# Attention over the slices regrouped by pairs of heads, with bf16 filler matmuls at six waits of TensorE

### What does this kernel compute?

```python
def gnn(x, adj, W, b):                      # one message-passing layer over 50000 nodes, 12500 edges
    neigh_mean = segment_sum(x[src], dst) / maximum(deg, 1)
    out = relu(concatenate([x, neigh_mean]) @ W + b)
    return out / maximum(norm(out), EPS)

def ffn(x, ...):                            # H=8 heads of D=64, G=64 slices, DIM=256
    fx_mid = (x @ W_fx + b_fx) by heads;  x_mid = (x @ W_x + b_x) by heads
    slice_weights = softmax((x_mid @ W_slice + b_slice) / temp)      # per node, head
    slice_norm = slice_weights.sum(over nodes)
    slice_token = einsum('bhnc,bhng->bhgc', fx_mid, slice_weights) / (slice_norm + 1e-05)
    q, k, v = slice_token @ W_q, slice_token @ W_k, slice_token @ W_v
    attn = softmax(einsum('bhgc,bhkc->bhgk', q, k) * SCALE)
    out_slice = einsum('bhgk,bhkc->bhgc', attn, v)
    out_x = einsum('bhgc,bhng->bhnc', out_slice, slice_weights)
    return out_x by nodes @ W_out + b_out

x = x + gnn(layernorm(x), edges, ...)
x = x + ffn(layernorm(x), ...)
```

### What does the change do?

The norms of the slices come from one matmul that spreads them over 64 partitions, and the reciprocal is taken of the spread 64 x 512 tile. The values are made transposed by one matmul with W_v twice side by side, laid out by pairs of heads, and multiplied with W_out (vw) ahead of the attention weights; the attention weights, transposed two heads at a time, then multiply vw and give M directly. Some copies move from VectorE to ScalarE, with the first split of slice weights on ScalarE ahead of the exponential. At six places TensorE executes bf16 matmuls of 256 columns (idle_work) whose result nobody reads: five at the start, four after the tokens, after the values, after vw and after the transposes, and eight after MH1, ahead of the wait for the last ML.

```diff
--- before.py
+++ after.py
@@ -126,7 +126,7 @@
         WfxA = sb("WfxA", [P, KC, HG])
         wq = sb("wq", [HD, HD])
         wk = sb("wk", [HD, HD])
-        wv = sb("wv", [HD, HD])
+        wv = sb("wv", [HD, 2, HD])
         wo = sb("wo", [P, HC, D])
         last_row = sb("last_row", [P, 1])
         fill = sb("fill", [P, TILES, D])
@@ -289,7 +289,8 @@
                     sp.dma_start(wfx_mid[:, :], W_fx[P:P + 1].rearrange("a n -> (a n)").partition_broadcast(P)).then_inc(late, 16)
                     sp.dma_start(wq[:, :], W_q).then_inc(late, 16)
                     sp.dma_start(wk[:, :], W_k).then_inc(late, 16)
-                    sp.dma_start(wv[:, :], W_v).then_inc(late, 16)
+                    sp.dma_start(wv[:, 0, :], W_v).then_inc(late, 16)
+                    sp.dma_start(wv[:, 1, :], W_v).then_inc(late, 16)
                     sp.dma_start(wo[:, :, :], W_out.rearrange("(k p) n -> p k n", p=P)).then_inc(late, 16)
 
                 sp.wait_ge(fill_ready, 4)
...
...
@@ -1150,20 +1151,19 @@
         MLH = sb("MLH", [P, HC, 2 * D], F32R)
         with ExitStack() as stage:
             zt = sb("zt", [P, KC, HG], stack=stage)
-            norm_c = sb("norm_c", [P, HC], stack=stage)
-            norm_r = sb("norm_r", [P, HC], stack=stage)
+            norm_c = sb("norm_c", [HD, HG], stack=stage)
             norm_b = sb("norm_b", [HD, HG], stack=stage)
             tokT = sb("tokT", [HD, HG], stack=stage)
             qT = sb("qT", [HD, HG], stack=stage)
             kT = sb("kT", [HD, HG], stack=stage)
-            val = sb("val", [HD, HC, 2, 2, HD], stack=stage)
+            val = sb("val", [P, HC, 2, SLICES], stack=stage)
             amax = sb("amax", [HD, HEADS], stack=stage)
             att = sb("att", [HD, HG], stack=stage)
             asum = sb("asum", [HD, HEADS], stack=stage)
             arec = sb("arec", [HD, HEADS], stack=stage)
             attn = sb("attn", [HD, HG], stack=stage)
-            attT = sb("attT", [HD, HG], stack=stage)
-            o2 = sb("o2", [P, HC, P], stack=stage)
+            attT = sb("attT", [P, HC, 2, SLICES], stack=stage)
+            vw = sb("vw", [P, HC, D], stack=stage)
             M = sb("M", [P, HC, D], stack=stage)
             wTg = sb("wTg", [P, SLOTS2, TILES * HG], stack=stage)
             x1g = sb("x1g", [P, SLOTS2, TILES * D], stack=stage)
@@ -1179,9 +1179,10 @@
             def steps_of(names):
                 return {name: i + 1 for i, name in enumerate(names.split())}
 
-            T = steps_of("norm_turned norm_spread tokens q k val scores att_turned o M0 M1")
-            V = steps_of("zt1 norm_c norm_r tokT qT val_even val_odd amax att_shift asum arec attn attT o2 M0 MH0 ML0 M1 MH1 ML1")
-            S = steps_of("zt0 norm_b kT att_exp")
+            T = steps_of("norm_spread tokens q k val scores vw0 vw1 att_turned M0 M1")
+            V = steps_of("zt1 norm_c norm_b tokT qT amax att_shift asum arec attn attT_even attT_odd "
+                         "M0 M1 ML0 ML1")
+            S = steps_of("zt0 kT val_even val_odd att_exp vw0 vw1 MH0 MH1")
 
             w_in = [sem(f"w_in{i}") for i in range(SLOTS2)]
             high = sem("wTH_ready")
@@ -1203,13 +1204,18 @@
             def by_tile(ap):
                 return ap.rearrange("p (t d) -> p t d", d=D)
 
+            def by_pair(ap):
+                return ap.rearrange("p (c g) -> p c g", c=HC)
+
             def of_parity(ap, odd):
                 return ap.rearrange("p (c a d) -> p c a d", c=HC, a=2)[:, :, odd, :]
 
             @block.gpsimd
             def _(pool):
-                pool.memset(val[:, :, 0, 1, :], 0.0).then_inc(cleared, 1)
-                pool.memset(val[:, :, 1, 0, :], 0.0).then_inc(cleared, 1)
+                pool.memset(val[0:HD, :, 1, :], 0.0).then_inc(cleared, 1)
+                pool.memset(val[HD:P, :, 0, :], 0.0).then_inc(cleared, 1)
+                pool.memset(attT[0:HD, :, 1, :], 0.0).then_inc(cleared, 1)
+                pool.memset(attT[HD:P, :, 0, :], 0.0).then_inc(cleared, 1)
 
             @block.tensor
             def _(pe):
@@ -1219,49 +1225,55 @@
                                          start=(k == 0), stop=(k == KC - 1))
                     return last
 
+                def idle_work(to, count):
+
+                    for _ in range(count):
+                        pe.matmul(to[:, 0:D], ones_bf[:, :], bias_z[:, :], start=True, stop=True)
+
+                idle_work(bank[0], 5)
                 pe.wait_ge(by_vector, V["zt1"])
-                for c in range(HC):
-                    last = pe.matmul(bank[0][:, c:c + 1], zt[:, 1, c * P:(c + 1) * P], last_row[:, :],
-                                     start=True, stop=True)
-                last.then_inc(by_tensor, 1)
+                pe.matmul(bank[2][0:HD, :], last_row[:, 0:1].to_broadcast([P, HD]), zt[:, 1, :],
+                          start=True, stop=True).then_inc(by_tensor, 1)
                 pe.wait_ge(by_scalar, S["zt0"])
-                for h in range(HEADS // 2):
-                    tokens(h)
-                pe.wait_ge(by_vector, V["norm_r"])
-                for c in range(HC):
-                    last = pe.matmul(bank[2][0:HD, c * P:(c + 1) * P], norm_r[:, c:c + 1].to_broadcast([P, HD]),
-                                     ident[:, :], start=True, stop=True)
-                last.then_inc(by_tensor, 1)
-                for h in range(HEADS // 2, HEADS):
+                for h in range(HEADS):
                     last = tokens(h)
                 last.then_inc(by_tensor, 1)
+                idle_work(bank[0], 4)
                 pe.wait_ge(by_vector, V["tokT"])
                 pe.matmul(bank[3][0:HD, :], wq[:, :], tokT[:, :], start=True, stop=True).then_inc(by_tensor, 1)
                 pe.matmul(bank[4][0:HD, :], wk[:, :], tokT[:, :], start=True, stop=True).then_inc(by_tensor, 1)
-                for h in range(HEADS):
-                    last = pe.matmul(bank[5][0:HD, hs(h)], tokT[:, hs(h)], wv[:, :], start=True, stop=True)
-                last.then_inc(by_tensor, 1)
+                pe.matmul(bank[5][:, :], wv[:, :, :].rearrange("p a d -> p (a d)"), tokT[:, :], start=True,
+                          stop=True).then_inc(by_tensor, 1)
+                idle_work(bank[0], 4)
                 pe.wait_ge(by_vector, V["qT"])
                 pe.wait_ge(by_scalar, S["kT"])
                 for h in range(HEADS):
                     last = pe.matmul(bank[0][0:HD, hs(h)], qT[:, hs(h)], kT[:, hs(h)], start=True, stop=True)
                 last.then_inc(by_tensor, 1)
-                pe.wait_ge(by_vector, V["attn"])
-                for h in range(HEADS):
-                    last = pe.transpose(bank[1][0:HD, hs(h)], attn[:, hs(h)], ident[0:HD, 0:HD])
-                last.then_inc(by_tensor, 1)
-                pe.wait_ge(cleared, 2)
-                pe.wait_ge(by_vector, V["attT"])
-                for h in range(HEADS):
-                    last = pe.matmul(bank[2][:, hs(h)], val[:, h // 2, h % 2].rearrange("p a d -> p (a d)"),
-                                     attT[:, hs(h)], start=True, stop=True)
-                last.then_inc(by_tensor, 1)
-                pe.wait_ge(by_vector, V["o2"])
+                pe.wait_ge(cleared, 4)
+                pe.wait_ge(by_scalar, S["val_odd"])
                 for c in range(HC):
-                    last = pe.matmul(bank[6 + c // 2][:, (c % 2) * D:(c % 2 + 1) * D], o2[:, c, :], wo[:, c, :],
-                                     start=True, stop=True)
+                    to = bank[6 + c // 2][:, (c % 2) * D:(c % 2 + 1) * D]
+                    last = pe.matmul(to, val[:, c].rearrange("p a g -> p (a g)"), wo[:, c, :], start=True, stop=True)
                     if c % 2:
                         last.then_inc(by_tensor, 1)
+                idle_work(bank[3], 4)
+                pe.wait_ge(by_vector, V["attn"])
+                for c in range(HC):
+                    last = pe.transpose(bank[1][:, c * SLICES:(c + 1) * SLICES], attn[:, c * P:(c + 1) * P],
+                                        ident[0:HD, 0:HD])
+                last.then_inc(by_tensor, 1)
+                idle_work(bank[3], 4)
+                pe.wait_ge(by_vector, V["attT_odd"])
+                for c in range(HC):
+                    if c % 2 == 0:
+                        pe.wait_ge(by_scalar, S[f"vw{c // 2}"])
+                    last = pe.matmul(bank[2 + c // 2][:, (c % 2) * D:(c % 2 + 1) * D],
+                                     attT[:, c].rearrange("p a g -> p (a g)"), vw[:, c, :], start=True, stop=True)
+                    if c % 2:
+                        last.then_inc(by_tensor, 1)
+                pe.wait_ge(by_scalar, S["MH1"])
+                idle_work(bank[0], 8)
                 pe.wait_ge(by_vector, V["ML1"])
 
                 def step(turn, j):
@@ -1291,18 +1303,15 @@
                                     ALU.subtract).then_inc(low, 1)
 
                 v.tensor_copy(zt[:, 1, :], bank[7][:, :]).then_inc(by_vector, 1)
```

(57 more changed lines are left out.)

### What did one profiled run look like?

The page is one execution under the profiler, slowest core; times in us unless marked ns, Lnnn a source line. Parts: engine busy times, 40 slices in busy tenths (PEclk is TensorE's granted clock), DMA queues, the critical chain, the costliest instruction groups (busy, mean ns, idle before and its releaser), DMA issues. The chain is left out here.

```text
span 2673.3 us, 55042 instructions
## 1 busy us (share of the span) xinstructions
PE 2552.8 (95%) x14793; PEld 2191.0 (82%) x14793; DVE 2330.9 (87%) x4861; ACT 1866.0 (70%) x3638; POOL 1911.4 (72%) x1651
## 2 busy tenths in 40 slices
PE   6888769999999999999999999999999899999999
PEld 5666658888888888888888888888887688888888
DVE  5666479999999999999999999999998488888888
ACT  2444468888888888888888888888887233333332
POOL 4888659999999999999999999999999100000000
PEclk8999989999999999999999999999999899999999
DMA  7994234344343343343443443433432599999996
GB/s 252 344 354 152 73 127 158 143 157 151 140 156 152 146 157 144 146 157 144 154 155 141 151 155 143 157 149 141 157 145 96 225 366 375 374 375 375 378 372 258
DMA packets 152302, 541.14 MB, mean 202 GB/s; under 512 B 18527, under 2 KB 20011, under 8 KB 152254
## 3 DMA queue, kind: packets, MB, share of 16 engines
q1 hardware_dynamic: 141388, 515.48, 50.7%
q0 software_dynamic: 9408, 24.25, 3.0%
q10 hardware_dynamic: 1458, 0.84, 0.1%
HBM read 272.39 MB, written 269.57 MB: 203 GB/s over the span
## 5 line engine op out<-in xcount | busy, mean ns | idle before, releaser
L1278 PE MATMUL banks<-MLH,wTH 128*128 128x512 f32 x1568 | 550.5, 394 | 2.4 <-DVE MLH L1333 2.4
L884 POOL TENSOR_TENSOR wL<-w,wH 128x1024 fp32r<-128x1024 f32 x196 | 471.3, 2405 | 2.8 <-ACT wH L1022 2.7
L1370 ACT ACTIVATE wTH<-wTg 128x2048 fp32r<-128x2048 f32 x98 | 187.7, 1916 | 367.7 <-PE banks L1279 367.7
L1279 PE MATMUL banks<-MLH,wTL 128*128 128x256 f32 x1568 | 438.2, 279 | 0.0
L899 POOL TENSOR_TENSOR w<-e,erec 128x1024 f32<-128x1024 f32 x196 | 374.6, 1911 | 0.3 <-DVE erec L979 0.3
L1278 PEld LDWEIGHTS banks<-MLH,wTH 128*128 128x128 f32 x1568 | 294.5, 188 | 73.1 <-DVE MLH L1333 2.9
L1072 PE MATMUL banks<-CL,yTH 128*128 128x512 f32 x784 | 325.1, 415 | 4.1 <-DVE yTL L984 4.0
L1090 PE MATMUL banks<-wL,yH 128*128 128x512 f32 (+1 forms) x784 | 326.2, 416 | 2.7 <-POOL wL L884 2.7
L1092 PE MATMUL banks<-wH,yL 128*128 128x512 f32 (+1 forms) x784 | 312.0, 398 | 0.0
L1094 PE MATMUL banks<-wH,yH 128*128 128x512 f32 (+1 forms) x784 | 309.5, 395 | 0.0
L1073 PE MATMUL banks<-CH,yTL 128*128 128x512 f32 x784 | 309.1, 394 | 0.0
(11 more groups left out here) (212 smaller groups left out, 6920.7 us busy)
## 6 DMA issues: line engine op xcount, KB each, us to landing
wT_s<-wT SPq DMA_DIRECT2D x196, 512.0 KB, 3.1
wTg<-wT_s SPq DMA_DIRECT2D x98, 1024.0 KB, 7.2
nbr<-fill SPq DMA_DIRECT2D x98, 512.0 KB
ns<-nbr SPq DMA_DIRECT2D x98, 512.0 KB, 4.9
x_s<-x SPq DMA_DIRECT2D x98, 512.0 KB, 2.7
x1g<-x_s SPq DMA_DIRECT2D x98, 512.0 KB, 8.9
xs<-in_x SPq DMA_DIRECT2D x97, 512.0 KB, 3.8
out_x<-res SPq DMA_DIRECT2D x97, 512.0 KB, 5.8
```

The source lines that it names most:

```text
L884: pool.tensor_tensor(wL[:, r2, :], w[:, r2, :], wH[:, r2, :].bitcast(F32), ALU.subtract).then_inc(wL_ready, 1)
L1278: pe.matmul(to[:, :], wTH[:, r, at], MLH[:, k, :], start=(k == 0), stop=False)
L1279: last = pe.matmul(to[:, D:2 * D], wTL[:, r, at], MLH[:, k, D:2 * D], start=False, stop=(k == HC - 1))
```

### How long did it take before?

| | before |
|---|---|
| time, median of 3 (lowest to highest) | 2676.38 us (2675.66 to 2676.72) |
| profiled execution | 2675.1 us, span 2673.3 us |
| TensorE busy | 2552.8 us, 95% |
| VectorE busy | 2330.9 us, 87% |
| ScalarE busy | 1866.0 us, 70% |
| mean granted TensorE clock | 0.986 |
| end of the node loop, first mixing matmul, end | 2088.8 us, 2117.75 us, 2673.3 us |

### What did the forecast say?

Mixing was taken as bound by gapless TensorE at full clock, waiting on attention's chain, so attention's savings come off the end. 4.8 + 0.6 - 0.4 + 1.2 + 1.1, about 7.3 us, gave 2669.1 us, range 2666.3 to 2672.0.

### Did it help?

About level: a run takes 0.32% less time than it did.

| | before | after |
|---|---|---|
| median over the compared executions (lowest to highest) | 2673.61 us (2669.48 to 2676.72, 8) | 2664.22 us (2663.73 to 2669.71, 8) |
| ratio | | 0.9968, 95% interval 0.9959 to 0.9977 |
| profiled execution, its span | 2675.1 us, 2673.3 us | 2664.11 us, 2662.3 us |
| first record of VectorE's copy of zt | 2089.16 us | 2088.63 us |
| first mixing matmul | 2117.75 us | 2112.28 us |

The kernel is faster by 0.32%, with an interval from 0.23% to 0.41%. The medians lie 9.4 us apart, the two profiled spans 11.0 us. Three stretches of the traces share these 11.0 us. The node loop ends 0.53 us earlier (2089.16 against 2088.63). Attention, from the copy of zt to the first mixing matmul, takes 23.65 us where it took 28.59, 4.94 less. From there to the end, where no instruction was changed, it takes 550.02 us where it took 555.55, and so 5.5 us less.

The account below looks back on a forecast made before the run.

Parts of the forecast that it names:

- The attention term: Attention over the slices, between node loop and mixing loop: 4.8 + 0.6 - 0.4 + 1.2 + 1.1, about 7.3 us saved.
- The last row: From the first product with attention weights to mixing: wo multiplied into the values during the softmax saves about 4.8 us.
- the cost ahead of the scores: Ahead of the scores in attention: the fillers, behind one 0.86 us value matmul, cost about 0.4 us.
- The front: Start of attention: dropped column matmuls and L1232, largely taken back by a reciprocal of about 3 us; saved 1.2 us.
- The transposes: Attention weights in attention: four transposes instead of eight save 0.6 us.
- The fillers' term: First mixing matmuls: eight fillers after MH1 and busier TensorE save about half or more of 1.7 us lost; 1.1 summed.
- The strongest rival: Mixing loop: transfers set the true pace, TensorE waits for wTg, time ends at 2676 us; chance of within 0.2%: 0.18.

### Why was the prediction right about the side and wrong about the size?

The forecast was 7.3 us less, 2669.1 us, in a range of 2666.3 to 2672.0. The median after is 2664.22 us, below the range. The side was right. Of the 9.4 us that were gained, 5.2 came from a faster mixing loop, whose tiles the change had moved in SBUF, and about 4.2 from attention.

**The main cause that it missed: where the weight tiles lie.** The forecast took the pace of the mixing loop as given, so that only what attention saves would come off the end. About half of the 9.4 us came from the mixing loop itself (the last loop, which multiplies the split slice weights with M), whose instructions did not change. The resized attention tiles pushed the tiles of that loop by 2240 bytes, among them the split slice weights, which TensorE loads as weights: as allocated, from 96 to 32 bytes past a multiple of 128. A group of 512 nodes then took 5.547 us instead of 5.600, with TensorE busy throughout at full clock in both, and 98 groups make 5.2 us. The kernel before with nothing but unused bytes that move its tiles to the new places took 2670.11 us against 2674.94 (ratio 0.9984, 0.9975 to 0.9994). The changed kernel with its weight tiles put back at the old places took 2670.54 against 2674.0 (0.9982, 0.9972 to 0.9993). (Each ratio differs a little from the quotient of its two medians, which lies inside the interval.) The product of the two ratios is 0.9966, and the whole change measured 0.9968. Five tiles moved together (the loaded and the split slice weights, x and the result), so which of them counts is not shown. All tested places are legal: the Trainium skill, page "SBUF — State Buffer", section "Operand start alignment", says an operand need only start at a multiple of its element size. The runs agree that such places work, and show that they are not equally fast.

**The attention term was too large: 4 to 5 us, not 7.3.** With the tiles put back, the regrouped attention and its fillers are worth 0.18% of 2674.0, 4.8 us, but the interval of that ratio reaches from 1.9 to 7.5 us. The whole gain of 9.4 us (interval 6.1 to 11.0) less the 5.2 us of the loop leaves 4.2 us (0.9 to 5.8), and that excludes 7.3. In the profiled pair attention fell from 28.59 to 23.65 us. Part by part (zt is the copied token sums, tokT the normed tokens, attn the attention weights, attT their transpose):

| from, to | before | after | saved | forecast |
|---|---|---|---|---|
| copy of zt to end of tokT (2089.16 to 2097.88; 2088.63 to 2095.27) | 8.72 | 6.64 | 2.1 | 1.2 |
| end of the key product to end of the scores (2099.86 to 2101.76; 2097.25 to 2101.33) | 1.90 | 4.08 | -2.2 | -0.4 |
| end of attn to the start of the product with attT (2105.51 to 2107.48; 2105.09 to 2106.87) | 1.97 | 1.78 | 0.2 | 0.6 |
| from there to the first mixing matmul (to 2117.75; to 2112.28) | 10.27 | 5.41 | 4.9 | 4.8 |

The last row was read rightly: multiplying the values with W_out during the softmax takes the product of values and attention weights, the copy of its result and the two slow output products off the chain. The old part took 10.25 to 10.27 us in all five traces of the old attention, the new one 5.15 to 5.61 us in three.

The step that failed is the cost ahead of the scores, put at 0.4 us, with all of it at full clock; it measured 2.2 us. TensorE had nothing to do for 2.5 us (2092.85 to 2095.32) while VectorE took the reciprocal, then began on the products of the tokens, and its granted clock stood at 0.50 from 2098.0 to 2104.8. The value matmul took 1.21 us instead of 0.86, the four fillers 0.97 and the scores 1.90 instead of 0.97. The clock also stood at 0.50 in the values and scores of the two other traces of the new attention. That the wait for the reciprocal brings the clock down is likely, but no run took the wait away, and the clock fell in this part in one trace of the old attention too.

The front, from the copy of zt to tokT, gained 2.1 us where 1.2 had been forecast, and this was luck of the clock. In the profiled trace before, it ran at 0.50 up to 2097.7. With nothing but 64 or 32 spare bytes the old front ran at 1.00 and took 5.48 and 5.49 us, while the new one took 6.64 us at 1.00 in all three of its traces. At equal clock the new front is 1.2 us slower: the reciprocal over 512 elements took 3.36 us (about 3 had been worked out from the small ones), and that is more than the dropped matmuls gave back. The transposes gained 0.2 us instead of 0.6, as they began only at 2105.44, behind four fillers, and attT is now copied in two pieces, 0.88 us together instead of 0.69.

**The fillers' term of 1.1 us does not show.** Without any of the 29 fillers the changed kernel took 2665.73 us against 2674.94 (0.9967, 0.9955 to 0.9978), where it measured 0.9968 with them. The times leave up to some 4 us either way open, but the trace shows why 1.1 us did not come. The eight ahead of mixing did not bring it to full clock: the clock fell at 2111.66 while they ran, and the first group of mixing still ran at 0.50 until 2115.1 us. They ended after the last piece of MLH (M in its two halves), which was done at 2111.91, and the first mixing matmul began at 2112.28. Mixing ran at half clock for 2.8 us instead of 3.4, worth an estimated 0.3 us, and the delay of 0.3 us took that back.

**Chance took part of the trace.** Unchanged, the kernel before took 29.5 us for attention in one execution and 28.6 in another. With the tiles at the new places it took 28.2, and with nothing but 64 or 32 spare bytes it took 25.3 us (2089.08 to 2114.41, and 2091.90 to 2117.23), as the clock stayed at 1.00 until 2100.0 and 2102.7. The three traces of the new attention, one of them without fillers, took 23.6, 24.2 and 25.5 us. The means, 27.4 of five and 24.4 of three, lie 2.9 us apart, so the 4.9 us of the profiled pair are partly luck. The Trainium skill, page "TensorE: Matmul & The Clock Gate", section "What's actually happening", says the number of matmuls at the low clock varies from run to run of one kernel; these traces agree, as the scores of the unchanged kernel took 0.97 us in one execution and 1.72 in the other. The 0.53 us at the end of the node loop belong here too: before, the clock stood at 0.50 from 2087.46, ahead of anything that the change touches, and after it did not.

**The base moved.** The forecast started from 2676.38 us, the median of three. Over eight executions the kernel before has 2673.61 us, 2.8 us of the 4.9 us by which the forecast lay too high. The other 2.1 us are the 5.2 us of mixing that it did not have, less the 3.1 us by which it had attention and the start of mixing too high.

**The strongest rival did not come true.** By it, transfers at 0.98 of their engines were the true pace of mixing, so that nothing saved ahead would come off the end. In the faster mixing loop the DMA share reads 1.00 from 2200 to 2300 us at 376 GB/s, 375 before, and TensorE still had no gap: ScalarE's split of slice weights waited for TensorE to free its buffer, 351.3 us in all from 2115 us on, and not for a transfer.

### What carries over to other kernels?

When a change resizes or adds tiles, compare the pace of loops that it does not touch, by the period of an instruction that comes once per turn: an engine that is busy all the time at full clock can still be 1% faster or slower. To price an edit by itself, give both kernels the same addresses with unused bytes, and try a few places of the tiles from which TensorE loads its weights in its longest loop. Fillers for the clock are worth testing alone, since here taking them out made no difference that the times can tell. Before a saving in a short chain is credited to an edit, compare the same part at the same granted clock: the new front looked 2.1 us faster in one pair of traces and is 1.2 us slower at full clock.

### What did the runs show of the hardware that was not expected?

- With float32r weights of 128 x 128 and MLH moved by 256 bytes or not at all, a pair of loads and matmuls of 512 and 256 columns took 5.547/16 = 0.3467 us with wTH (the high part of the slice weights) as allocated 32 bytes past a multiple of 128, 0.3500 at 96 past, and 5.653/16 = 0.3533 at a multiple itself. These are 832, 840 and 848 cycles of 2.4 GHz. The aligned place was the slowest. An estimate from the Trainium skill, page "TensorE: Matmul & The Clock Gate", section "Wait — 56ns, not 53.3ns?", columns by 2.4 GHz and 2.5 ns per matmul, gives 0.325 us for the two; every trace here is above it, and the measurement decides.
- Not settled: wTg, x1g, wTH, wTL and res (the loaded slice weights and x, the split parts, the result) always moved together. VectorE's instructions kept their 2.29 us in every placement, so I read the difference as loading of weights from wTH and wTL, but neither was moved alone. A start 64 bytes past a multiple of 128, and other sizes of load, were not tried; beyond the four places nothing shows that the distance to a multiple of 128 is what counts. Two places 2176 bytes apart, 17 times 128 and so no multiple of 256, gave the same pace, which speaks for 128 and against a larger power.
- VectorE's reciprocal of 64 x 512 took 3345 ns beside 196 ns for 64 x 8, 6.2 ns for each further element of a partition, where the addition of norm_c over the same 512 elements took 0.69 us. The groups by shape on VectorE in the changed kernel:

```profile
L980 DVE RECIPROCAL erec<-esum 128x16 f32<-128x16 f32 x196 | 47.3, 241 | 0.1
L575 DVE RECIPROCAL r_count<-total 128x1 f32<-128x1 f32 x98 | 13.1, 134 | 4.3 <-ACT total L337 4.1 <-issue 0.2
L1309 DVE RECIPROCAL norm_b<-norm_c 64x512 f32<-64x512 f32 x1 | 3.3, 3345 | 0.0
...
L1324 DVE RECIPROCAL arec<-asum 64x8 f32<-64x8 f32 x1 | 0.2, 196 | 0.0
```
